# Reordering the prologue of a fused image-embedding, attention and mixture-of-experts kernel

### Which function is being tuned?

```python
def reference(x, txt, ...):
    h = tok(x, ln1_w, W, ln2_w)      # patchify, layernorm * ln1_w, @ W.T, layernorm * ln2_w, + sin/cos position
    h = concatenate([h, txt], axis=1)                    # (32, 16 + 32, 256)
    h = h + attn(layernorm(h), Wq, bq, Wk, bk, Wv, bv, Wo, bo, Wks, bks)
    return h + ffn(layernorm(h), shared_w1, ..., router_w, router_b, exp_w1, ...)

# attn: 16 heads of 16; the keys are min(top_k_idx, pos) for k = 64 >= T = 48, so all causal keys are used,
#       and the token's own key fills the places that are left over
# ffn:  gelu(x @ w1 + b1) @ w2 + b2 for the shared expert, plus the two chosen experts, weighted
```

### What does the change do?

Four lists are reordered; no operation is added or taken away. GpSimd clears v among its first memsets and takes the first head root ahead of the root of image 2's patches. VectorE takes image 0's embedding and statistics ahead of scaling image 1, and normalises round 0 ahead of the statistics of image 2. TensorE embeds image 1 after the scores of units 0 and 1. ScalarE runs the first exponential ahead of the second keys and the value copies. `TOK_ROOTS` is the order of the eight roots of the embedding (0 to 3 patches, 4 to 7 images).

```diff
@@ -258,7 +258,7 @@
 
             return 5 if isinstance(t, int) and t == ALL_TILES - 1 else 4
 
-        TOK_ROOTS = (0, 1, 4, 2, 5, 3, 6, 7)
+        TOK_ROOTS = (0, 4, 1, 2, 5, 3, 6, 7)
         TOK_BANK = {0: (2, 3, 5), 1: (2, 3, 4), 2: (6, 7, 7), 3: (6, 7, 7)}
 
         block = ctx.enter_context(nc.Block())
@@ -373,6 +373,7 @@
             g.memset(xf_s[:, 0, :], 0.0).then_inc(S["zero_set"], 1)
             g.memset(half[:], -0.5).then_inc(S["pool_set"], 1)
             g.memset(one8[:], 1.0).then_inc(S["fill_set"], 1)
+            g.memset(v[:], 0.0).then_inc(S["v_zeroed"], 1)
             g.memset(xn_t[:, :, :, SEQ:], 0.0).then_inc(S["fill_set"], 1)
             g.memset(order_f[:], 0.0).then_inc(S["fill_set"], 1)
 
@@ -436,10 +437,9 @@
             token_root(0)
             g.memset(pr[:], 0.0).then_inc(S["pr_zeroed"], 1)
             token_root(1)
-            g.memset(v[:], 0.0).then_inc(S["v_zeroed"], 1)
             token_root(2)
+            head_root(0)
             token_root(3)
-            head_root(0)
             token_root(4)
             token_root(5)
             pool.wait_ge(S["bias3_loaded"], 16 * HALF)
@@ -648,15 +648,16 @@
                 s.activation(g_exp[:], g_lg[:], ACT.Exp).then_inc(S["rt_exp"], 1)
 
             turned(0)
-            turned(1)
             for n in range(R_TILES):
                 xn_tile(0, n)
-            for k in range(KD):
-                queries(0, k)
-                keys(0, k)
+            turned(1)
+            queries(0, 0)
+            keys(0, 0)
+            queries(0, 1)
+            exps(0)
+            keys(0, 1)
             values(0, 0)
             values(0, 1)
-            exps(0)
             for i in range(ROUNDS):
                 before, after = i > 0, i + 1 < ROUNDS
                 for u in range(UNITS):
@@ -885,18 +886,18 @@
             dve.wait_ge(S["txt0_loaded"], 16)
             for n in range(1, R_TILES):
                 tile_stats(0, n)
-            patch_stats(1, 1)
             dve.wait_ge(S["c_loaded"], 16 * C_LOADS)
             for c in range(PAIR):
                 e.tensor_scalar(bq_of[:, c], vcols[:, KP:KP + KD], parity[:, 2 + c:3 + c], None, ALU.mult)\
                     .then_inc(S["bq_set"], 1)
-            scale_patches(1)
-            image_stats(2, 0)
-            patch_stats(3, 2)
+            image_stats(1, 0)
+            patch_stats(2, 1)
             embed(0)
             spread(0, "ve_ready", tiles=(0,))
+            scale_patches(1)
+            head_normalise(0)
+            patch_stats(3, 2)
             scale_patches(2)
-            head_normalise(0)
             image_stats(4, 1)
             patch_stats(5, 3)
             embed(1)
@@ -1299,17 +1300,18 @@
                                                  [:, PAIR * r + e], start=e == 0, stop=e == PAIR - 1)
                 last.then_inc(S["av"], 1)
 
-            for i in range(2):
-                turn_patches(i)
-                embed(i)
+            turn_patches(0)
+            embed(0)
             for n in range(R_TILES):
                 transpose_xn(0, n)
+            turn_patches(1)
             pe.wait_ge(S["wq_loaded"], 16 * 2)
             project(0, 0, 0)
             project(0, 1, 0)
             project(0, 0, 1)
             scores(0, 0)
             scores(0, 1)
+            embed(1)
             project(0, 1, 1)
             pe.wait_ge(S["wv_loaded"], 16 * 2)
             make_values(0, 0)
```

### What did one profiled run look like?

How to read it: one execution, slowest core, us unless ns; L and a number is a source line. 1 busy time by engine, 2 the same in 40 slices (tenths; PEclk the granted TensorE clock), 3 DMA queues, 4 the chain that set the end, 5 groups by cost and what they waited for, 6 DMA issues and landing times.

```text
span 510.0 us, 14631 instructions
## 1 busy us (share of the span) xinstructions
PE 439.2 (86%) x5002; PEld 381.0 (75%) x5003; DVE 277.5 (54%) x719; ACT 172.0 (34%) x394; POOL 265.6 (52%) x284
## 2 busy tenths in 40 slices
PE   3657887987988488996999999999999999999980
PEld 2435756766767376995899998998999999999970
DVE  4853265496565466752655445555454455554682
ACT  1032342644442314231333333333333333333320
POOL 2550151464242421778998988969775541001771
PEclk9797588998987777997999999999999999999995
DMA  8982000010010006332455555555474221111443
GB/s 261 361 286 83 3 3 3 3 34 4 4 44 4 32 12 216 114 114 72 150 192 167 196 184 171 197 181 160 134 228 146 78 51 41 41 33 39 129 137 118
DMA packets 33162, 56.44 MB, mean 111 GB/s; under 512 B 4384, under 2 KB 24352, under 8 KB 33120
## 3 DMA queue, kind: packets, MB, share of 16 engines
q0 software_dynamic: 9664, 33.82, 20.3%
q1 hardware_dynamic: 22032, 21.51, 13.0%
q10 hardware_dynamic: 1424, 0.51, 0.5%
HBM read 41.41 MB, written 14.42 MB: 109 GB/s over the span
## 4 chain that ended last, share of the span: by engine, by line
PE 44%; POOL 9%; issue 5%; DMA 5%; DVE 2%; ACT 0%; DVEq 0%; POOLq 0%; SPq 0%
PE ps L1382 35%; PE ps L1411 5%; POOL rows L526 4%; POOL raw L552 4%; DMA xs<-rows 3%; PE ps L1373 2%; DMA raw<-ys,slot_i 1%; PE ps L1225 1%; PE ps L1248 1%; DMA rows<-xf,slot_i 0%; DVE h L1054 0%; ACT xf_t L643 0%; PE ps L1237 0%; DMA ys<-y 0%; PE ps L1276 0%
## 5 line engine op out<-in xcount | busy, mean ns | idle before, releaser
L1382 PE MATMUL ps<-ring,h_hi 128*128 (+1 forms) x672 | 132.9, 291 | 0.9 <-DVE h_lo L1025 0.9
L1382 PE MATMUL ps<-ring,x_hi 128*128 (+1 forms) x344 | 119.3, 408 | 2.5 <-issue 2.5
L1382 PEld LDWEIGHTS ps<-ring,h_hi 128*128 128x128 f32 x672 | 109.0, 194 | 1.2 <-issue 1.1
L402 POOL TENSOR_TENSOR ring<-raw,ring 128x1024 fp32r<-128x1024 f32 x40 | 95.6, 2391 | 3.0
L1382 PE MATMUL ps<-ring,h_lo 128*128 (+1 forms) x336 | 95.9, 286 | 0.0
L697 ACT CAST h_hi<-ps 128x512 fp32r<-128x512 f32 x84 | 45.1, 589 | 122.1 <-PE ps L1411 122.0
L1382 PEld LDWEIGHTS ps<-ring,x_hi 128*128 128x128 f32 x344 | 65.8, 191 | 15.5 <-issue 2.7
L1017 DVE TENSOR_TENSOR hp<-ps,b1s 128x512 f32<-128x512 f32 x86 | 58.6, 690 | 28.3 <-ACT hg L706 22.9
L1382 PE MATMUL ps<-ring,x_lo 128*128 (+1 forms) x172 | 68.0, 395 | 0.0
L1382 PEld LDWEIGHTS ps<-ring,h_lo 128*128 128x128 f32 x336 | 65.3, 194 | 0.0
L1025 DVE TENSOR_TENSOR h_lo<-ps,h_hi 128x512 fp32r<-128x512 f32 x84 | 54.0, 684 | 15.6 <-ACT h_hi L697 15.5
(11 more groups left out here) (135 smaller groups left out, 585.1 us busy)
## 6 DMA issues: line engine op xcount, KB each, us to landing
raw<-in_exp_w POOLq DMA_DIRECT2D x16, 1024.0 KB, 6.2
raw<-in_shared_w POOLq DMA_DIRECT2D x4, 1024.0 KB, 5.8
b1s<-in_exp_b POOLq DMA_DIRECT2D x8, 512.0 KB, 6.7
rows<-xf_s SPq DMA_DIRECT2D x1, 3968.0 KB, 16.4
xs<-rows SPq DMA_DIRECT2D x31, 128.0 KB, 2.1
ys<-y SPq DMA_DIRECT2D x31, 128.0 KB, 1.7
px<-in_patches SPq DMA_DIRECT2D x4, 384.0 KB, 5.9
own<-xf SPq DMA_DIRECT2D x4, 384.0 KB, 4.3
```

Source lines behind the costliest of these rows:

```text
L402: g.tensor_tensor(dst(SPLIT), piece, dst(0).bitcast(F32), ALU.subtract).then_inc(S["w_lo"], 1)
L1382: ins = t_.matmul(dst, x_part[:, k, :], w_part, start=(k, c) == (0, 0), stop=(k, c) == (chunks - 1, 2))
```

### How long did it take before?

| what | value |
|---|---|
| time, median of 3 runs | 511.12 us (507.57 to 513.45) |
| the profiled execution's own time | 511.8 us |
| its span in the trace | 510.0 us |
| PE busy | 439.2 us (86%) |
| DVE busy | 277.5 us (54%) |
| ACT busy | 172.0 us (34%) |
| POOL busy | 265.6 us (52%) |
| share of the chain that ended last: PE | 44% |
| share of that chain: PE line L1382, the expert matmuls | 35% |

### What did the forecast say?

A chain to the first exponential, no engine full, bounds the first 50 us: 39.07 - 3.8 - 3.5 + 4.34 + 7.3 = 43.4 us, 2.3 us earlier. With a few tenths, 2.6 us off 511.1: 508.5 us, between 504.8 and 512.2.

### What happened to the run time?

The edit saved 1.5% of the run time.

| what | before | changed |
|---|---|---|
| median, 20 runs each | 509.36 us (506.55 to 513.59) | 507.44 us (498.83 to 513.54) |
| ratio, 95% interval | | 0.9853 (0.9814 to 0.9893) |
| span and mean granted clock, trace 1 | 510.0 us at 0.915 | 507.9 us at 0.920 |
| trace 2 | 511.4 us at 0.915 | 501.5 us at 0.930 |
| trace 3 | 511.1 us at 0.914 | |

The ratio leaves out the executions over 1.5% above the fastest of their kernel, which are 11 of the changed kernel's 20 and none of before, while the medians take in all. Over all 20 the plain mean fell by 3.3 us (510.1 to 506.8 us), and the changed kernel's median and mean lie inside the forecast range.

A forecast was written before the change was run, and what follows sets the result against it.

The forecast's parts named there:

- First term: Prologue: GpSimd's clearing of v no longer slows VectorE's scaling of image 1; chain up to the scores about 3.8 us earlier.
- Second term: Scores of units 0 and 1: weight loads come about 9 us later, so most of the 4.70 us hole goes; 3.5 us off.
- Third term: Cost ahead of the first exponential: image 1's embedding, 4.34 us, now follows the scores, then 7.3 us of VectorE.
- the second keys' and value copies: Around the first exponential: key and value copies then overlap the reductions, worth a few tenths of a us.
- The way to the other side: Hole stays at the scores or returns behind displaced weight loads: exponential at 46.9 us, 1.2 us late, kernel 512.4 us.

### Why was the prediction wrong?

**The main cause.** The changed kernel is not shorter at an equal TensorE clock; its gain comes as a higher granted clock. Span times mean granted clock, a yardstick for the length of an execution apart from its clock, averages 467.8 us over 42 executions of the kernel before and 467.5 us over 26 of the changed one. The mean granted clock averages 0.9211 before (0.911 to 0.934) and 0.9264 after (0.914 to 0.944). At a product of 467.8 us this is an estimated 2.9 us of span (507.9 to 505.0), and over 20 executions each the plain mean time fell by 3.3 us. The ratio of 0.9853 shows more because it sets the nine fastest executions of the changed kernel, at a mean clock of 0.935, against all 20 of before.

**Where it shows.** One trace of before (510.0 us at 0.915) and one of the changed kernel (501.5 us at 0.930) differ by 8.5 us: 0.1 lies ahead of the first transposes of the attention probabilities (48.50 and 48.42 us), 4.4 in unit 0, the first of 16 attention units, 3.1 from unit 1 to unit 15, and 1.0 behind. Unit 0 is the clearest place: it took 9.2 and 9.7 us at a granted clock of 0.97 and 0.91 in two traces of the changed kernel, and 13.6, 11.7 and 11.8 us at 0.51, 0.71 and 0.71 in three of before. Executions of one kernel differ too: in the two of the changed kernel, image 1's embedding took 2.86 us and 5.49 us, and the first exponential started at 43.80 and 47.68 us. The Trainium skill, on the page "TensorE: Matmul & The Clock Gate", Part 1: The HAM clock gate, says that the moment at which the clock changes depends on where the monitor stands when the kernel begins, and so differs from run to run. The traces agree that it differs from run to run; on what it depends no run here shows.

**First term, the clearing: right in kind.** The forecast had the chain 3.8 us earlier because the clearing of v no longer runs beside VectorE's scaling. The statistics of image 0's embedding started at 15.92 us; before they started at 18.96 us, so 3.0 us were won. At the first scores, which started at 31.82 us before and at 30.07 and 29.00 us after, 1.8 and 2.8 us of it were left. With the clearing moved alone the scaling took 0.68 us instead of 3.84 us.

**Second term, the hole in the scores: right in kind.** Without the weight loads beside it TensorE's stop amid the scores was 2.18 us instead of 4.70 us; 3.5 us had been taken off, 2.5 us went (3.2 to 3.3 us against the other two traces of before, with 5.38 and 5.46 us). With the loads moved alone the stop was 1.78 us.

**Third term, the embedding behind the scores: mis-sized where the clock falls.** It was priced at 4.34 us plus 7.3 us of VectorE, one number for all executions; it took 2.86 or 5.49 us, plus 7.6 us. In the first case the exponential started at 43.80 us, close to the forecast 43.4 us, by two misses that cancel: the scores ended at 33.36 us instead of the forecast 31.8 us, and the embedding was 1.5 us shorter than priced. In the second it started at 47.68 us. That order is what spends the other gains. With the embedding put back ahead of the scores, and all else as changed, the exponential started at 39.54 and 38.20 us, 6.1 and 7.5 us earlier than the 45.68 us of before; the kernel took 500.07 us (four executions; ratio to before 0.9797, 0.9729 to 0.9865), and the product fell to 462.1 us on average, 5 to 6 us below both kernels.

**The steps that failed.** The forecast held that the second keys' and value copies would overlap the reductions and be worth a few tenths. Their matmuls do not overlap: half of the value matmuls wait for the second keys, which now stand behind the exponential, and run on TensorE ahead of the first transposes. With 3.78 us of them in between, these start 4.6 us behind the exponential instead of 2.8 us, and the 1.9 us won at the exponential in the faster trace are gone at the transposes (48.42 against 48.50 us). With the copies put back ahead of the exponential alone, the transposes started 2.8 us behind it and the product was 465.9 us, 1.6 us below the changed kernel's. The larger failure is that the sum had no term for the clock: the lengths of one trace stood for all executions, so a gain of 2.6 us was forecast from the chain alone, where by the products the chain gave nothing and the clock gave the gain. That 2.6 us lies near the 3.3 us by which the plain mean fell is luck. The way to the other side, a hole that stays or comes back, did not occur; in one trace the exponential still started later than it had it (47.68 against 46.9 us), by way of the embedding at a lower clock.

**What stays open.** Why the new order is granted the higher clock is not settled. The value matmuls that now run straight into unit 0's transposes bear on it: with their copies put back ahead of the exponential, unit 0 took 10.9 us at a clock of 0.73, and the mean clock of ten executions was 0.922, that of before. But filling TensorE's pause ahead of those transposes in the kernel before, with matmuls of no use, held the clock into unit 0 as well (10.65 us at 0.84) and did not shorten the kernel (ratio 1.0038, 0.9997 to 1.0079; mean clock 0.922). The clearing alone gave 0.9912 (0.9868 to 0.9956) and the late loads alone 0.9939 (0.9877 to 1.0000), each at a mean clock 0.004 to 0.005 above the kernel before on the same chip, so a share of the gain may come with either. The mean clocks of the two kernels come from several chips; on the one chip where both are on record they are 0.919 (17 executions, 511.3 us on average) and 0.923 (6 executions, 507.9 us).

### What carries over to other kernels?

Where executions of a kernel differ, set the span of each beside its mean granted clock before asking what an edit did: here the product of the two told a shorter chain (462 us) from a higher clock (468 us, as before), which the medians alone did not. Take it over many executions: three traces of the kernel before, all at a low clock, made the difference look larger than 42 executions did. When a step is moved ahead in one engine's list, follow what its new predecessors produce for the other engines: a copy put behind an exponential moved TensorE's matmuls with it, and an embedding put behind the scores put 7.6 us of VectorE on the chain. A part of a reorder can cost what the others win, so put parts back one at a time.

### What did the runs show of the hardware?

TensorE stopped amid the scores in all eleven traces, and at a place of its own list rather than for data: behind 164 of 192 matmuls where image 1's embedding (12 matmuls) precedes them, behind 176 where it follows. The stop took 1.78 to 2.19 us with no large load under way, and 4.70 to 5.62 us beside 3.3 MB of weights and biases. The DMA records of the traces point to a refill of instructions. One queue of kind "instruction" moves packets of 16,384 bytes, and the first of them in each execution ends 1.2 to 1.5 us before TensorE goes on, in every trace. With no large load it started between 0.6 us before and 0.02 us after TensorE stopped; beside the loads it started 2.4 to 3.0 us after. So the loads seem to lengthen the stop by delaying this packet; no run changed the packet alone. The Trainium skill, on the page "Runtime: NRT & Kernel Launch", Instruction fetch mechanics, says that instructions are fetched in blocks of 16 KiB over a DMA queue and that crossing a block is mostly hidden. The page of the profile agrees on the blocks (31 packets and 0.51 MB on this queue, about 16.4 KB each, in the first trace of before); if the stop is such a crossing, it was not hidden here.

A granted clock kept up in one stretch need not shorten the kernel: with the pause filled, unit 0 took 10.65 us instead of 11.7 to 13.6 us and unit 1's transposes started 1.7 to 2.6 us earlier than in the three traces of before, but unit 15's started at 173.15 us, no earlier than there (172.82 to 174.19 us).
